# Key, query and gate projections as three fp32r matmuls each

### What does this kernel compute?

```python
xn  = LN(x)                                   # [16, 512, 128]
q, k, v = split(xn @ w_qkv.T + b_qkv)
q = silu(q); k = softmax(k, over rows)        # 16 heads of 8
out = q @ (k.T @ v)                           # by head
out = LN(out) * ln_g + ln_b
gate = sigmoid((xn @ w_g1.T + b_g1) @ w_g2.T + b_g2)
x = x + LN((out * gate) @ w_out.T + b_out)
# then: x + LN(shared expert + top 2 of 8 routed experts, capacity 1280)
```

### What was edited?

The normalised, transposed batch is kept as a rounded part xn_hi (ScalarE's copy) and a remainder xn_lo (a new VectorE subtraction, low_x, once per batch). The key and query weights and the product of the two gate weights are split the same way once, ahead of the steps. Each of the three projections is then three fp32r matmuls into the same bank. Weights that are used only in the setup move into the buffer raw, which the experts' weights fill later; their first load waits for the setup. The weight of v is loaded by itself and stays fp32.

```diff
-            wqkv = sb1("wqkv", [P, 3 * H])
-            wg = sb1("wg", [P, H])
-            xn_t = sb1("xn_t", [P, N])
+            wqk, wo, wo_half = raw[:, 0:2 * H], raw[:, 2 * H:3 * H], raw[:, 3 * H:4 * H]
+            wv = sb1("wv", [P, H])
+            wqk_hi = sb1("wqk_hi", [P, 2 * H], F32R)
+            wqk_lo = sb1("wqk_lo", [P, 2 * H], F32R)
+            wg_hi = sb1("wg_hi", [P, H], F32R)
+            wg_lo = sb1("wg_lo", [P, H], F32R)
+            xn_hi = sb1("xn_hi", [P, N], F32R)
+            xn_lo = sb1("xn_lo", [P, N], F32R)
...
 # SyncE
-                loads = [(wqkv[:, :], w_qkv_t), (wo[:, :], w_out_t), ...
+                loads = [(wqk, w_qkv_t[:, 0:2 * H]), (wv[:, :], w_qkv_t[:, 2 * H:3 * H]), (wo[:, :], w_out_t), ...
...
+                sp.wait_ge(S["setup_dve"], 8)
                 for dst, src in expert_loads(0):
...
 # ScalarE, turn_xn
-                    copy(xn_t[:, :], turn_ps[:, :]).then_inc(S["xnT"], 1)
+                    copy(xn_hi[:, :], turn_ps[:, :]).then_inc(S["xnT"], 1)
...
 # ScalarE, setup
                 nc.scalar.mul(wo_half[:, :], wo[:, :], 0.5).then_inc(S["setup_act"], 1)
+                copy(wqk_hi[:, :], wqk).then_inc(S["setup_act"], 1)
+                act.wait_ge(S["wg_psum"], 1)
+                copy(wg_hi[:, :], small_ps[:, 0:H]).then_inc(S["wg_hi_done"], 1)
...
 # VectorE
+                def low_x(b):
+                    v.wait_ge(S["xnT"], b + 1)
+                    need(v, S["g_in"], b)
+                    v.tensor_tensor(xn_lo[:, :], turn_ps[:, :], xn_hi[:, :].bitcast(F32),
+                                    ALU.subtract).then_inc(S["xn_lo"], 1)
...
 # VectorE, step
                     if share:
                         hidden(m, c + 2)
+                    if ahead:
+                        low_x(i + 1)
...
 # VectorE, setup
-                v.wait_ge(S["wg_psum"], 1)
-                v.tensor_copy(wg[:, :], small_ps[:, 0:H]).then_inc(S["wg_copied"], 1)
+                low_x(0)
+                v.wait_ge(S["setup_act"], 3)
+                v.tensor_tensor(wqk_lo[:, :], wqk, wqk_hi[:, :].bitcast(F32),
+                                ALU.subtract).then_inc(S["wg_copied"], 1)
+                v.wait_ge(S["wg_hi_done"], 1)
+                v.tensor_tensor(wg_lo[:, :], small_ps[:, 0:H], wg_hi[:, :].bitcast(F32),
+                                ALU.subtract).then_inc(S["wg_copied"], 1)
...
 # TensorE
+                def by_features(dst, w_hi, w_lo):
+                    mm(dst, w_lo, xn_hi[:, :], start=True, stop=False)
+                    mm(dst, w_hi, xn_lo[:, :], start=False, stop=False)
+                    return mm(dst, w_hi, xn_hi[:, :], start=False, stop=True)
...
 # TensorE, turn_xn
-                    need(pe, S["xnT"], b)
+                    need(pe, S["xn_lo"], b)
...
 # TensorE, step
-                        pe.wait_ge(S["xnT"], i + 1)
+                        pe.wait_ge(S["xn_lo"], i + 1)
+                        if isinstance(i, int) and i == 0:
+                            pe.wait_ge(S["wg_copied"], 2)
...
-                        mm(kg_ps[:, :], wqkv[:, H:2 * H], xn_t[:, :], start=True, stop=True).then_inc(S["k_in"], 1)
+                        by_features(kg_ps[:, :], wqk_hi[:, H:2 * H], wqk_lo[:, H:2 * H]).then_inc(S["k_in"], 1)
...
-                        mm(q_ps[:, :], wqkv[:, 0:H], xn_t[:, :], start=True, stop=True).then_inc(S["q_in"], 1)
+                        by_features(q_ps[:, :], wqk_hi[:, 0:H], wqk_lo[:, 0:H]).then_inc(S["q_in"], 1)
...
-                        mm(kg_ps[:, :], wg[:, :], xn_t[:, :], start=True, stop=True).then_inc(S["g_in"], 1)
+                        by_features(kg_ps[:, :], wg_hi[:, :], wg_lo[:, :]).then_inc(S["g_in"], 1)
...
                         if ahead:
-                            pe.wait_ge(S["xnT"], i + 2)
+                            pe.wait_ge(S["xn_lo"], i + 2)
                         transposes(turn_ps, xf[1 - q]).then_inc(S["xfT_ps"], 1)
```

More of the change, by code:

```diff
@@ L111, in sb1 @@
                 return c1.enter_context(nc.sbuf_tensor("a_" + name, shape, dt))
-            wqkv = sb1("wqkv", [P, 3 * H])
-            wo = sb1("wo", [P, H])
-            wo_half = sb1("wo_half", [P, H])
+            wqk, wo, wo_half = raw[:, 0:2 * H], raw[:, 2 * H:3 * H], raw[:, 3 * H:4 * H]
+            g1, g2 = raw[0:8, 4 * H:5 * H], raw[0:8, 5 * H:6 * H]
+            bo_row, bo_c, ones_row = raw[0:1, 6 * H:7 * H], raw[0:1, 7 * H:8 * H], raw[0:1, 8 * H:9 * H]
+            wv = sb1("wv", [P, H])
             wo_sum = sb1("wo_sum", [P, 1])
             wo_c = sb1("wo_c", [P, H])
-            g1 = sb1("g1", [8, H])
-            g2 = sb1("g2", [8, H])
-            wg = sb1("wg", [P, H])
+            wqk_hi = sb1("wqk_hi", [P, 2 * H], F32R)
+            wqk_lo = sb1("wqk_lo", [P, 2 * H], F32R)
+            wg_hi = sb1("wg_hi", [P, H], F32R)
+            wg_lo = sb1("wg_lo", [P, H], F32R)
             bqkv = sb1("bqkv", [P, 3])
@@ L127, in build @@
             bv_row = sb1("bv_row", [P, H])
-            bo_row = sb1("bo_row", [1, H])
             bo_sum = sb1("bo_sum", [1, 1])
-            bo_c = sb1("bo_c", [1, H])
             bo_hi = sb1("bo_hi", [1, H], F32R)
             bo_lo = sb1("bo_lo", [1, H], F32R)
-            ones_row = sb1("ones_row", [1, P])
             ones_r = sb1("ones_r", [1, P], F32R)
@@ L211, in build @@
             turn_ps, kg_ps, q_ps, oy_ps, small_ps, gate_ps, up_ps, sy_ps = bank
-            names = ("consts ident weights zeros_ready filled setup_dve setup_act wg_psum wg_copied bg_ready wo_sums bo_centred bo_hi "
+            names = ("consts ident weights zeros_ready filled setup_dve setup_act wg_psum wg_hi_done wg_copied bg_ready wo_sums bo_centred bo_hi "
                      "sd_sums sd_centred s_hi_done s_lo_done "
-                     "stats1 mv1 ve12 rs12 ve_o rs_o xn xnT_ps xnT q_in k_in g_in kmax kbias exp silu_q tanh_g "
+                     "stats1 mv1 ve12 rs12 ve_o rs_o xn xnT_ps xnT xn_lo q_in k_in g_in kmax kbias exp silu_q tanh_g "
                      "ekT_ps ek aT_ps aT kv_ps kvn kvh rksum kvm out_ps ssq_o on onT_ps oa u y_ps ssq_y "
@@ L259, in _ @@
             def _(sp):
-                loads = [(wqkv[:, :], w_qkv_t), (wo[:, :], w_out_t), (g1[:, :], w_g1), (g2[:, :], w_g2_t),
+                loads = [(wqk, w_qkv_t[:, 0:2 * H]), (wv[:, :], w_qkv_t[:, 2 * H:3 * H]), (wo[:, :], w_out_t), (g1[:, :], w_g1), (g2[:, :], w_g2_t),
                          (bqkv[:, :], b_qkv_t),
@@ L509, in _ @@
                 turn_xn(0)
-                act.wait_ge(S["weights"], 12 * 16)
+                act.wait_ge(S["weights"], 13 * 16)
                 nc.scalar.activation(wr_hi[:, :], wr[:, :], ACT.Copy).then_inc(S["setup_act"], 1)
                 nc.scalar.mul(wo_half[:, :], wo[:, :], 0.5).then_inc(S["setup_act"], 1)
+                copy(wqk_hi[:, :], wqk).then_inc(S["setup_act"], 1)
+                act.wait_ge(S["wg_psum"], 1)
+                copy(wg_hi[:, :], small_ps[:, 0:H]).then_inc(S["wg_hi_done"], 1)
                 act.wait_ge(S["setup_dve"], 2)
@@ L659, in output_weights @@
                 def output_weights():
-                    v.wait_ge(S["setup_act"], 2)
+                    v.wait_ge(S["setup_act"], 3)
                     v.tensor_tensor(wr_lo[:, :], wr[:, :], wr_hi[:, :].bitcast(F32), ALU.subtract).then_inc(S["setup_dve"], 1)
@@ L982, in step @@
                         if isinstance(i, int) and i == 0:
-                            pe.wait_ge(S["wg_copied"], 1)
                             pe.wait_ge(S["bg_ready"], 1)
                         transposes(small_ps, ek_t).then_inc(S["ekT_ps"], 1)
-                        mm(kg_ps[:, :], wg[:, :], xn_t[:, :], start=True, stop=True).then_inc(S["g_in"], 1)
+                        by_features(kg_ps[:, :], wg_hi[:, :], wg_lo[:, :]).then_inc(S["g_in"], 1)
                     if project:
@@ L1006, in step @@
                         pe.wait_ge(S["aT"], i + 1)
-                        mm(small_ps[:, 0:H], a_t[:, :], wqkv[:, 2 * H:3 * H], start=True, stop=True)\
+                        mm(small_ps[:, 0:H], a_t[:, :], wv[:, :], start=True, stop=True)\
                             .then_inc(S["kv_ps"], 1)
@@ L1057, in _ @@
                 turn_xn(0)
-                pe.wait_ge(S["weights"], 12 * 16)
+                pe.wait_ge(S["weights"], 13 * 16)
                 mm(small_ps[:, 0:H], g1[:, :], g2[:, :], start=True, stop=True)
```

### Where does the old version spend its time?

How to read it: one execution, slowest core, us unless ns; L and a number is a source line. 1 busy time by engine, 2 the same in 40 slices (tenths; PEclk the granted TensorE clock), 3 DMA queues, 4 the chain that set the end, 5 groups by cost and what they waited for, 6 DMA issues and landing times. The chain is left out here.

```text
span 776.0 us, 13437 instructions
## 1 busy us (share of the span) xinstructions
PE 662.2 (85%) x3284; PEld 498.5 (64%) x3284; DVE 542.6 (70%) x1854; ACT 453.8 (58%) x1111; POOL 526.8 (68%) x475
## 2 busy tenths in 40 slices
PE   4678999999999999976599999999979878878851
PEld 2455666666666666654488888888868656656630
DVE  5658989999899988775355565655448586676853
ACT  3557676767676777643366666666636453545521
POOL 3526777777787788877266656656658878888763
PEclk9769999999999999999699999999989999999985
DMA  7500111111112000000321333231021232223424
GB/s 251 200 15 32 40 30 36 39 39 39 37 39 68 9 7 8 9 5 4 88 89 56 96 103 101 95 95 56 22 61 41 62 71 69 71 59 55 72 63 61
DMA packets 30250, 46.40 MB, mean 60 GB/s; under 512 B 7008, under 2 KB 15184, under 8 KB 30212
## 3 DMA queue, kind: packets, MB, share of 16 engines
q1 hardware_dynamic: 22020, 32.33, 12.5%
q0 software_dynamic: 8192, 13.63, 9.1%
HBM read 26.03 MB, written 23.07 MB: 63 GB/s over the span
## 5 line engine op out<-in xcount | busy, mean ns | idle before, releaser
L343 POOL DMA_INDIRECT slot_x<-a_wide,a_slot_now x128 | 136.0, 1063 | 57.5 <-issue 35.0
L1493 POOL DMA_INDIRECT routed<-slot_y,idx x128 | 138.2, 1080 | 48.0 <-issue 40.8
L1235 POOL TENSOR_TENSOR h_lo<-hid,h_hi 128x512 fp32r<-128x512 f32 (+1 forms) x96 | 110.2, 1151 | 82.0 <-ACT h_hi L1181 81.9
L1263 DVE TENSOR_TENSOR hid<-gated,bank 128x512 f32<-128x512 f32 (+1 forms) x96 | 57.3, 597 | 73.7 <-PE bank L1324 48.9
L331 POOL TENSOR_TENSOR a_rs<-a_ve,mhalf 128x4 f32<-128x4 f32 (+1 forms) x52 | 67.6, 1300 | 39.1 <-DVE a_ve L741 23.2
L1174 ACT ACTIVATE gated<-bank 128x512 f32<-128x512 f32 (+1 forms) x96 | 50.5, 526 | 63.6 <-PE bank L1324 49.5
L1627 PE MATMUL bank<-xf_hi,s_lo 128*128 (+1 forms) x128 | 56.8, 443 | 31.3 <-DVE t_hid L1528 28.6
L1441 ACT ACTIVATE t_h_hi<-t_hid 128x512 fp32r<-128x512 f32 x64 | 40.2, 628 | 62.6 <-DVE t_hid L1528 62.6
L1322 PE MATMUL bank<-xt_hi,w_lo 128*128 128x512 f32 (+1 forms) x192 | 70.8, 369 | 1.4 <-DVE xt_lo L1254 1.4
L1323 PE MATMUL bank<-xt_lo,w_hi 128*128 128x512 f32 (+1 forms) x192 | 68.6, 357 | 0.0
L1324 PE MATMUL bank<-xt_hi,w_hi 128*128 128x512 f32 (+1 forms) x192 | 68.6, 357 | 0.0
(11 more groups left out here) (203 smaller groups left out, 1901.4 us busy)
## 6 DMA issues: line engine op xcount, KB each, us to landing
slot_x<-a_wide SPq DMA_DIRECT2D x10, 512.0 KB
res<-x SPq DMA_DIRECT2D x16, 256.0 KB, 2.7
xg<-slot_x SPq DMA_DIRECT2D x16, 256.0 KB, 2.8
slot_y<-y_rows SPq DMA_DIRECT2D x16, 256.0 KB, 2.1
out<-fin SPq DMA_DIRECT2D x16, 256.0 KB, 2.0
slot_x<-a_wide,a_slot_now POOLq DMA_INDIRECT x128
raw<-rg SPq DMA_DIRECT2D x8, 256.0 KB, 2.9
raw<-ru SPq DMA_DIRECT2D x8, 256.0 KB, 3.2
```

Source lines behind the costliest of these rows:

```text
L343: g.indirect_dma_start(out=slot_x, out_offset=bass.IndirectOffsetOnAxis(ap=slot_now[q][:, c:c + 1], axis=0), in_=tile_of(xf[q], c % J), in ...
L1235: g.tensor_tensor(h_lo[c % RING][:, 0:n], hid[c % 2][:, 0:n], h_hi[c % RING][:, 0:n].bitcast(F32), ALU.subtract).then_inc(R["r_hlo"], 1)
L1263: v.tensor_tensor(hid[c % 2][:, 0:n], gated[:, 0:n], up_ps[c % 2][:, 0:n], ALU.mult).then_inc(R["r_hid"], 1)
L1493: gp.indirect_dma_start(out=tile_of(routed[w][c // J], c % J), out_offset=None, in_=slot_y, in_offset=bass.IndirectOffsetOnAxis(ap=idx[w][ ...
```

### What were the times without the change?

| what | value |
|---|---|
| time, median of 3 runs (lowest to highest) | 774.89 us (773.26 to 776.89) |
| span of the profiled execution | 776.0 us |
| TensorE busy | 662.2 us (85%) |
| VectorE busy | 542.6 us (70%) |
| ScalarE busy | 453.8 us (58%) |
| GpSimd busy | 526.8 us (68%) |
| first and last key projection start | 10.5 and 309.3 us |
| 120 to 180 us: TensorE, VectorE, ScalarE, GpSimd busy | 56.31, 54.27, 42.64, 47.03 of 60 us |
| granted TensorE clock, 60 to 340 us | 1.00 |

### What was predicted before the run?

TensorE and VectorE were taken to alternate in setting the attention step of about 20 us, VectorE's piece nearly gapless. 774.9 us plus 5.5 (+5 for 13 steps, +0.5 at the start) gave about 780 us, range 774.5 to 785.

### What happened to the run time?

Run time went up by 0.83%.

| what | before | changed |
|---|---|---|
| time, median (lowest to highest) | 775.3 us (773.26 to 776.89, 4 runs) | 781.48 us (780.98 to 782.03, 4 runs) |
| ratio to before, 95% interval | | 1.0083 (1.0064 to 1.0102) |
| span of the profiled execution | 776.0 us | 779.2 us |
| TensorE, VectorE busy, whole span | 662.2, 542.6 us | 658.3, 547.0 us |
| TensorE, VectorE busy, 120 to 180 us | 56.31, 54.27 us | 54.78, 54.29 us |

The kernel became 6.2 us slower. Both profiled executions stand close together because the one of before was longer than its timed runs: a profiled time lies 1.9 us above its span (781.1 against 779.2 us), and 776.0 + 1.9 is more than the slowest timed run.

A forecast was written before the change was run, and what follows sets the result against it.

The forecast's parts named there:

- up by 0.4: Attention stage: net change per step, the new VectorE subtraction's 0.6 to 0.68 us against TensorE's 0.23 us saving: +0.4 us.
- 0.23 us of TensorE's gate projection comes off the circle: Attention steps: gate projection plus first bias matmul go from 1.29 to about 1.06 us, shortening the step-setting loop by 0.23 us.
- the circle: Attention stage: one TensorE piece (gate and up through aT) and one long VectorE piece alternate, setting the 20 us step.
- The key and query projections buy only more waiting: Attention steps: these projections save about as much together (0.23 us), but TensorE waits for xf_lo right behind them.
- the strongest counter-case (768 us): Attention stage: TensorE, over 90% busy, is the real pacer; projections save about 0.5 us a step; chance of faster 0.10.
- 13 steps pay 5 us: Attention stage: of 15 steps preparing a next batch, the first two have idle VectorE time; 13 pay, +5 us.
- The start costs 0.5 us: Start: first key projection waits for three weights' remainders from ScalarE and VectorE, partly offset by shorter projection: +0.5 us.
- The routed stage keeps its code: Routed stage, behind the attention: code unchanged, so no time was added to the forecast for it.

### Why was the prediction right in its number, and where it was wrong?

The forecast was 780 us (774.5 to 785), slower by about 5 us; measured were 781.48 us against 775.3, and 780.91 against 773.71 in a second set. The direction and its reason hold: the added VectorE subtraction of 128x512 (low_x) is what costs, and TensorE's saving does not reach the end. With the subtraction alone added to the kernel before, the time rose from 774.32 to 778.75 us (ratio 1.0068, 1.0046 to 1.0091); with the new matmuls and the split weights alone, the rounded part read twice and no subtraction, it was 774.86 us (ratio 1.0000, 0.9986 to 1.0014). That is the main cause of the outcome. But two steps of the argument missed, and that the number came out well is luck: the steps cost less than half of what was charged, and costs that the argument did not have filled the gap.

The routing mask, which the comparisons make, came 0.18 us later and the step went from 20.12 to 20.29 us (20.15 in the first trace of before), not up by 0.4. With the subtraction moved behind the comparisons, hence behind the stall, the step was 20.56 us; with half of the columns of GpSimd's subtractions left out of the changed kernel, 19.47 us, and the time 771.23 us, below before's 774.78.

The Trainium skill, SBUF — State Buffer, section Who interferes with whom, says that a VectorE instruction with two SBUF inputs contends with a GpSimd instruction that reads SBUF, and that the second to start is blocked completely. For GpSimd's 128x512 subtraction the traces agree: the held ones of the steady steps (the comparison, the 128x4 difference, the product with the head mask) read two SBUF tensors, while low_x itself, with one input in SBUF and one in PSUM, kept its 0.68 us where it started inside such a subtraction (at 83.96 us, GpSimd's from 83.92 to 85.19, in the kernel with low_x behind the comparisons). For other GpSimd work they do not: a GpSimd instruction of 128x8, which reads SBUF too, held nothing in 1.69 us, not even a VectorE product of two SBUF tensors that started in the middle of it. The second trace of the changed kernel, GpSimd and then VectorE:

```profile
107.58 1.69 POOL L333 TENSOR_TENSOR a_rs<-a_ve,mhalf 128x8 f32<-128x8 f32 x1
```

```profile
108.35 0.22 DVE L666 TENSOR_TENSOR a_picked<-a_placed,a_oh 128x64 f32<-128x64 f32 x1
```

So in this kernel it is GpSimd's large subtraction that has to be looked for, and the measured lengths decide.

**"0.23 us of TensorE's gate projection comes off the circle": wrong.** In front of aT, the TensorE product that VectorE waits for, 0.15 us was saved: from the transposes of ek_t to aT it is 2.90 us in place of 3.05. Nothing of it came off the step, as VectorE's next instruction waits for ScalarE's silu, 6.49 to 6.57 us behind the key maximum (the VectorE reduction that opens each batch's softmax) before and after. ScalarE's chain from exp through tanh and a 1.28 us table load ended 0.2 us behind TensorE's aT before the change and 0.4 us behind it after. The wait view of before named only aT, since VectorE's copy of aT (0.29 us) ran until the silu was there and left no idle time for it. With the new matmuls alone the step stayed at 20.11 us.

**"The key and query projections buy only more waiting": right.** TensorE's wait for xf_lo behind them went from 0.45 to 0.76 us. TensorE's busy time fell by 0.5 us per step, just what the strongest counter-case (768 us) would have turned into time; it turned into waits.

**"13 steps pay 5 us": wrong by its price.** From the key maximum of step 3 to that of step 15, the two traces of the changed kernel take 243.22 and 243.06 us, the two of before 241.21 and 240.71: 2.2 us in 12 steps.

**"The start costs 0.5 us": not contradicted.** The first key maximum comes 0.7 us later (13.30 against 12.57), and that of step 3 at 70.0 and 70.1 us against 69.6 and 69.1. But in the other kernels that point lies anywhere between 67.8 and 70.9 us, so no more is to be read from it.

**"The routed stage keeps its code", and hence nothing was charged behind the attention: partly wrong.** Behind the key maximum of step 15 the traces of the changed kernel take 1.4 us longer on the mean (465.97 and 465.42 against 465.17 and 463.43). Of that, 0.9 us is the last store, which landed after 2.9 in place of 2.0 us, in both traces of the changed kernel. An instruction transfer of 0.01 MB ran at that time, in none of before's. With the subtraction alone, and with the matmuls alone, there was no such transfer and the stores took 2.0 us; all four traces of kernels with both parts have it. So it takes both parts to bring it on. That it is the length of the program, and that the transfer is what delays the store, are inferences.

The mean of the two traces of each kernel thus gives 0.7 + 2.2 + 1.4 = 4.3 us. The timed sets give 6.2 and 7.2 us, so 2 to 3 us are in no trace. Most of them lie on the side of before: its two traces have spans of 776.0 and 773.2 us, while in three sets of timed runs its median span was 771.8 to 772.9 us; those of the changed kernel, 779.2 and 778.6 us, are as long as its timed runs (778.5 to 780.2). What before does faster in its shorter runs stays open, as none of those was traced. In timed sets the parts nearly add up: 4.4 us for the subtraction alone, 0.5 for the matmuls alone (within chance), and 0.9 for the last store make 5.8.

### What carries over to other kernels?

A busy engine is not an engine at work: where a small instruction is recorded at several times its usual length, look at what the engine that shares its access to SBUF did until then, and take that length as slack in front of it and not as work. Work added ahead of such a stall is cheap (0.6 us of it made the step 0.17 us longer here), behind it it costs more (0.44 us), and what ends the stall is where time is to be won: half of GpSimd's subtractions, left out, was worth 0.8 us per step. Before a saving is booked on the engine that a wait names, look at what the instruction behind the wait needs: a second chain that ends 0.2 us later kept all of it here.

### What did the hardware show that was not expected?

- A VectorE instruction of 128x4 took 0.91 us, and the second of two of 128x32 1.31 us, while GpSimd subtracted 128x512 values in SBUF; otherwise they took 0.14 and 0.18 us. The time is in the duration, not in the idle time. With GpSimd's subtraction halved, from 1.26 to 0.73 us, the first fell to 0.38 us.
- One SBUF input is no protection: where VectorE's scale-and-add of one 128x4 SBUF tensor (a_ve_o) came first behind the start of GpSimd's subtraction, it took 1.25 us in place of 0.16, in three steps of each trace of before and in the last step of the changed kernel. The second trace of the changed kernel, where GpSimd's ran from 327.67 to 328.94:

```profile
327.71 1.26 DVE L828 TENSOR_SCALAR a_ve_o<-a_ssq_o 128x4 f32<-128x4 f32 x1
```

- A 128x512 product with three fp32r matmuls costs TensorE 0.70 us from start to start (0.23 us each) against 0.86 us for plain fp32, but its first one behind fp32 transposes takes 0.32 us. The two bias matmuls of one row took 0.33 us each, behind fp32 and fp32r alike, where the prediction had put the first's length down to the fp32 work ahead of it.
- The last store of 256 KB landed after 2.9 us in place of 2.0 us where an instruction transfer ran beside it.
